# A graph U-Net's last full-graph convolution, split into kept features and spread rows

### What does this kernel compute?

```python
def _gcn(x, A, W, b):
    n = A.shape[0]
    Ah = A + 2.0 * jnp.eye(n, dtype=A.dtype)
    deg = Ah.sum(axis=1)
    d_safe = jnp.where(deg > 0, deg, 1.0)
    dn = jnp.where(deg > 0, jax.lax.rsqrt(d_safe), 0.0)
    An = dn[:, None] * Ah * dn[None, :]
    return An @ (x @ W) + b
...
x = _bn(jax.nn.relu(_gcn(x, adj, conv_w[0], conv_b[0])), bn_g[0], bn_b[0])
xs, adjs, perms = ([x], [adj], [])
for i in range(1, DEPTH + 1):                    # DEPTH = 3: 1024, 512, 256 nodes
    A2 = _augment(A)                             # (A + I) @ (A + I), diagonal cleared
    x, A, perm = _topk_pool(x, A2, pool_w[i - 1])
    x = _bn(jax.nn.relu(_gcn(x, A, conv_w[i], conv_b[i])), bn_g[i], bn_b[i])
    ...
for i in range(DEPTH):
    j = DEPTH - 1 - i
    res, Aj, perm = (xs[j], adjs[j], perms[j])
    up = jnp.zeros_like(res).at[perm].set(x)
    x = res + up
    x = _gcn(x, Aj, conv_w[DEPTH + 1 + i], conv_b[DEPTH + 1 + i])
    if i < DEPTH - 1:
        x = jax.nn.relu(x)
    x = _bn(x, bn_g[DEPTH + 1 + i], bn_b[DEPTH + 1 + i])
...
# the block behind it (the fourth)
support = adj @ input
h = jnp.concatenate([input, support], axis=1)
return h @ weight
```

### Which lines change?

Conv6 is computed as a sum of two products. Kept features: `res0 @ W6` is formed at level 0 (`kept`), scaled, split into two f16 parts, and written to DRAM. It is read back into `y6_back`, and its product with the adjacency (`skip`, 192 matmuls) is made in pieces, by `skip_product(n)`, at the places where `idle_product` stood from level 1 on. The adjacency comes for this in eight slabs of 512 columns (2 MB each, three buffers). Spread rows: conv5's result is multiplied by W6 without being spread, and its 1024 rows meet the 1024 adjacency rows gathered by `perm[0]` (`kept_rows`): 8 x 3 x 4 matmuls. `upnat0`, `upin0` and the rank rows of level 0 are gone. The diagonal of the DRAM copies is overwritten with the value plus 2, which the last weight difference takes off again (-2 in place of -1). The adjacency parts for the last block's product are read back later, the high part's passes before the low part's.

```diff
-RANKS_BEFORE = {3: 2, 4: 1, 5: 0}
+RANKS_BEFORE = {3: 2, 4: 1}
...
+        y6_back = [view(big, 48 + 4 * j, [16, P], F16) for j in range(2)]
+        slabs = [view(big, 16 * s, [16, 512], F16) for s in range(3)]
+        kept_rows = [[view(big, (64 if r < 6 else -16) + 8 * r + 4 * j, [N0], F16) for j in range(2)] for r in range(8)]
...
-                    5: {2 * q: [("rankrow", q)] for q in range(4)}}[g].get(n, [])
+                    5: {2 * q: [("dnrow0b", q)] for q in range(4)}}[g].get(n, [])
...   SyncE, in rows_out(l), behind the a1T_rows stores
+                    if l == 1 and c == 0:
+                        for q in range(4):
+                            bk.wait_read(sp, "kept", q)
+                        sp.dma_start(y6_dram, view(mid, 16, [2 * N0], F16)).then_inc(sem("kept_out"), 16)
+                    if l == 1 and c == 6:
+                        two_on_diagonal()
+                if l == 1:
+                    for half in range(2):
+                        bk.wait_full(sp, f"sel0_7_{half}")
+                    sp.wait_ge(sem("kept_out"), 16)
+                    sp.dma_start(view(big, 48, [2 * N0], F16), y6_dram).then_inc(sem("kept_back"), 16)
+                    sp.wait_ge(sem("two_out"), 32)
+                    for n in range(3):
+                        slab_in(n)
                 for rt in range(TL[l]):
                     for q in range(QL[l]):
                         bk.wait_read(sp, f"nat{l}_{rt}_{q}")
...
+            def slab_in(n):
+
+                q, j = n // 2, n % 2
+                if n >= 3:
+                    slab_free(sp, n - 3)
+                sp.dma_start(slabs[n % 3],
+                             atp_dram[j][:, q * 512:(q + 1) * 512].rearrange("(t p) k -> p t k", p=P))\
+                    .then_inc(sem(f"slab_in{n % 3}"), 16)
+
+            pay_out(0)
+            rows_out(1)
+            slab_in(3)
+            pay_out(1)
+            slab_in(4)
             rows_out(2)
+            slab_in(5)
+            slab_in(6)
             pay_out(2)
-
-            for c in range(TL[3]):
-                bk.wait_full(sp, f"sel2_{c}")
-            for jt in range(0, 12, 4):
-                at_lo_in(jt)
-
-            bk.wait_full(sp, "upin0", 3)
-            at_lo_in(12)
+            slab_in(7)
...
+            slab_free(sp, 7)
+            for jt in (0, 4, 12):
+                at_hi_in(jt)
+            bk.wait_full(sp, "y6", 1)
+            at_lo_in(12)
+            for q in range(4):
+                bk.wait_full(sp, "conv6", q)
+            at_hi_in(8)
+            for jt in (0, 4, 8):
+                at_lo_in(jt)
...   GpSimd
             gather_features(0)
+            pool.wait_ge(sem("dny_out"), 16)
+            for r in range(8):
+                gather(dny_kept[:, r:r + 1], dny_dram, p0(r), sem("dny_kept"))
...
+            for r in range(8):
+                if r == 6:
+                    slab_free(pool, 5)
+                for j in range(2):
+                    gather(kept_rows[r][j], atp_dram[j], p0(r), sem(f"kept_rows{r // 2}"))
...   VectorE, conv(6)
+                    for q in range(4):
+                        sl = slice(q * 512, (q + 1) * 512)
+                        bk.wait_read(dve, "skip", q)
+                        bk.wait_read(dve, stage_dn, q)
+                        V.tensor_tensor(res0[:, sl], res0[:, sl], dn_row[0][:, sl], ALU.mult)\
+                            .then_inc(sem("skip_scaled"), 1)
...
                     if g == 6:
-                        V.tensor_scalar(z, z, cols[:, g:g + 1], None, ALU.add).then_inc(sem("z"), 1)
+                        dve.wait_ge(sem("skip_scaled"), q + 1)
+                        V.scalar_tensor_tensor(z, z, cols[:, g:g + 1], res0[:, sl], ALU.add, ALU.add)\
+                            .then_inc(sem("z"), 1)
...   TensorE
+            def skip_product(n):
+
+                for i in range(skip_done[0], min(skip_done[0] + n, 192)):
+                    q, step = divmod(i, 48)
+                    low = step >= 32
+                    slab = 2 * q + low
+                    k, y = (step - 32, 0) if low else divmod(step, 2)
+                    if i == 0:
+                        pe.wait_ge(sem("kept_back"), 16)
+                    if step == 0:
+                        bk.wait_free(pe, "skip", q)
+                    if step in (0, 32):
+                        pe.wait_ge(sem(f"slab_in{slab % 3}"), 16 * (slab // 3 + 1))
+                    ins = T.matmul(ps[:, bk.bank("skip", q), :], y6_back[y][:, k, :], slabs[slab % 3][:, k, :],
+                                   start=step == 0, stop=step == 47, skip_group_check=True)
...
+            def kept_product(y):
+
+                for q in range(2):
+                    y(q)
+                idle_product("conv6", 0, 5)
...
+                def step(r, q):
+                    pe.wait_ge(sem(f"kept_rows{r // 2}"), 64)
+                    for n, (j, xx) in enumerate(both):
+                        ins = T.matmul(ps[:, q, :], xx[:, r, :], kept_rows[r][j][:, q * 512:(q + 1) * 512],
+                                       start=r == 0 and n == 0, stop=r == 7 and n == 2, skip_group_check=True)
...
-                idle_product(f"score{l}", 0, 20 if l == 0 else 18 if l == 1 else 14)
+                if l == 0:
+                    idle_product("score0", 0, 20)
+                else:
+                    skip_product((0, 18, 14)[l])
...
+            for q in range(4):
+                bk.wait_free(pe, "kept", q)
+                for t in chunk_tiles(0, q):
+                    ins = T.matmul(aux("kept", q)[:, blk(t)], res0[:, t * P:(t + 1) * P], cw[:, 6, :],
+                                   start=True, stop=True)
+                bk.filled(ins, "kept", q)
             for rt in range(4):
                 if rt == 0:
-                    idle_product("selL0_0", 0, 24)
+                    idle_product("selL0_0", 0, 14)
...
-            for g, l in ((3, 2), (4, 1), (5, 0)):
-                idle_product(f"upnat{l}", 0, 14 if l == 2 else 18)
+            for g, l in ((3, 2), (4, 1)):
+                skip_product(14 if l == 2 else 18)
...
+            skip_product(192 - skip_done[0])
+            idle_product("y6", 0, 8)
+            conv(6, lambda q: pe.wait_ge(*at("bn", 5, q + 1)))
```

More of the change, by code:

```diff
@@ L247, in graph_stack_kernel @@
         diag_col = sb("diag_col", [P, 16])
+        diag_two = sb("diag_two", [P, 16])
+        diag_parts = sb("diag_parts", [P, 2, 16], F16)
+        dny_kept = sb("dny_kept", [P, 8])
         full = [sem(f"bank{b}_full") for b in range(8)]
@@ L287, in plan_gcn @@
                 bk.plan(f"rowsum{g}", 1)
-            for c in range(q):
+            for c in range(2 if g == 6 else q):
                 if g == 0:
@@ L302, in plan_gcn @@
                             bk.plan(f"nat{GL[g]}_{i[0]}_{i[1]}", 1)
+                        elif kind == "dnrow0b":
+                            bk.plan("dnrow0b", 1, first=i[0])
                         else:
@@ L308, in plan_pool @@
             bk.plan(f"scol{l}", 1)
-            bk.plan(f"rank{l}", 1, [3])
+            bk.plan(f"rank{l}", 1, [1 if l else 3])
             for t in range(TL[l]):
@@ L317, in graph_stack_kernel @@
         plan_pool(0)
+        bk.plan("kept", 4)
         for rt in range(4):
@@ L361, in graph_stack_kernel @@
             "x_hi": [(s, 4) for s in (1, 3)], "x_lo": [(s, 4) for s in (1, 3)],
-            "y_hi": [(0, 4), (6, 16)], "z": [(g, QL[GL[g]]) for g in convs],
+            "y_hi": [(0, 4), (6, 8)], "z": [(g, QL[GL[g]]) for g in convs],
             "bn_mv": [(g, 1) for g in convs], "bn_std": [(g, 1) for g in convs],
@@ L437, in turned, with slab_free @@
             return sem(f"b_turned{c % 3}"), 32 * (c // 3 + (1 if c % 3 == 2 else 0))
+        def slab_free(eng, n):
+            if n % 2:
+                bk.wait_full(eng, "skip", n // 2)
+            else:
+                eng.wait_ge(sem("slab_used"), n // 2 + 1)
         def sel_read(eng, l, c):
@@ L530, in turned_rows, with at_hi_in @@
                     sp.dma_start_transpose(sel_b[c % 3][j], b_ring[c % 2][j]).then_inc(sem(f"b_turned{c % 3}"), 16)
[L532 to L539, removed]
+            def at_hi_in(jt):
                 sp.dma_start(at_hi[:, jt:jt + 4, :],
@@ L542, in _, with two_on_diagonal @@
                     .then_inc(sem("at_hi_back"), 16)
+            def two_on_diagonal():
+                sp.wait_ge(sem("diag_two"), 1)
+                for r in range(2):
+                    sp.wait_ge(sem(f"b_in{r}"), 32 * 4)
+                for j in range(2):
+                    sp.dma_start(diagonal(atp_dram[j]), diag_parts[:, j, :].unsqueeze(2),
+                                 allow_slow_non_contiguous=True).then_inc(sem("two_out"), 16)
+            def slab_in(n):
[10 more added lines that the diff above has]
+            slab_in(4)
             rows_out(2)
+            slab_in(5)
+            slab_in(6)
             pay_out(2)
-            for c in range(TL[3]):
```

(125 more changed lines are left out.)

53 lines of the change are left out of this document (29 added, 24 removed).

### Where does the old version spend its time?

How to read it: one execution, slowest core, us unless ns; L and a number is a source line. 1 busy time by engine, 2 the same in 40 slices (tenths; PEclk the granted TensorE clock), 3 DMA queues, 4 the chain that set the end, 5 groups by cost and what they waited for, 6 DMA issues and landing times.

```text
span 763.5 us, 10322 instructions
## 1 busy us (share of the span) xinstructions
PE 727.0 (95%) x3784; PEld 390.3 (51%) x3784; DVE 263.5 (35%) x704; ACT 214.9 (28%) x418; POOL 146.4 (19%) x132
## 2 busy tenths in 40 slices
PE   8999999999989798999999999889989999999998
PEld 4555654565545554444444466444545444545455
DVE  4777674143475532000000011512233434115601
ACT  4866622222056432010000023520323220112311
POOL 3999800000024250210110000240030000000000
PEclk9999999999999999999999999999999999999999
DMA  8655199998003944654550004178528001100001
GB/s 310 221 191 198 69 401 405 334 330 276 1 1 105 410 145 86 142 161 110 138 137 27 27 28 166 61 253 344 209 76 328 3 0 55 56 1 7 1 1 55
DMA packets 58359, 112.11 MB, mean 147 GB/s; under 512 B 31064, under 2 KB 40176, under 8 KB 54992
## 3 DMA queue, kind: packets, MB, share of 16 engines
q1 hardware_dynamic: 52944, 88.64, 34.4%
q0 software_dynamic: 5376, 22.94, 8.7%
HBM read 75.12 MB, written 46.93 MB: 160 GB/s over the span
## 4 chain that ended last, share of the span: by engine, by line
PE 78%; DVE 9%; ACT 5%; DMA 4%; issue 2%; POOL 1%; POOLq 0%; DVEq 0%; ACTq 0%; SPq 0%
PE ps L1696 22%; PE ps L1431 19%; PE ps L1388 7%; PE ps L1595 5%; PE ps L1769 4%; PE ps L1384 4%; PE ps L1344 4%; PE ps L1351 2%; PE ps L1790 2%; PE ps L1544 2%; PE ps L1417 1%; ACT mid L851 1%; DMA big<-adj_unit,perm 1%; PE ps L1507 1%; PE ps L1624 1%
## 5 line engine op out<-in xcount | busy, mean ns | idle before, releaser
L1431 PE MATMUL ps<-big,mid 128*128 128x512 f16 (+1 forms) x768 | 170.5, 379 | 2.5 <-DVE mid L995 1.7
L1696 PE MATMUL ps<-big 128*128 (+1 forms) x768 | 166.7, 379 | 4.5 <-DVE big L1248 2.5
L1696 PEld LDWEIGHTS ps<-big 128*128 (+1 forms) x768 | 74.9, 98 | 94.3 <-issue 5.0
L1431 PEld LDWEIGHTS ps<-big,mid 128*128 128x128 f16 (+1 forms) x768 | 74.6, 98 | 91.8 <-issue 7.8
L709 ACT ACTIVATE mid<-ps 128x512 f32<-128x512 f32 (+2 forms) x53 | 30.1, 591 | 242.1 <-PE ps L1696 139.5
L1351 PE MATMUL ps<-ident,ones 128*128 128x512 f16 x392 | 95.1, 386 | 3.0 <-POOL plus_s L574 2.5
L1351 PEld LDWEIGHTS ps<-ident,ones 128*128 128x128 f16 x392 | 37.2, 99 | 43.0 <-issue 4.8
L1012 DVE SCALAR_TENSOR_TENSOR big<-ps,big 128x512 f16<-128x512 f32 x64 | 41.9, 687 | 23.8 <-ACT big L745 23.4
L1388 PE MATMUL ps<-mid 128*128 128x512 f32 x96 | 49.1, 594 | 0.0
L604 POOL TENSOR_TENSOR mid<-mid 128x2048 f32<-128x2048 f32 x10 | 45.3, 4531 | 0.0
L745 ACT ACTIVATE big<-ps 128x512 f16<-128x512 f32 x64 | 36.6, 595 | 23.3 <-PE ps L1384 23.2
(11 more groups left out here) (207 smaller groups left out, 757.7 us busy)
## 6 DMA issues: line engine op xcount, KB each, us to landing
adjT_part<-big SPq DMA_DIRECT2D x8, 2048.0 KB, 21.8
big<-adjT_part SPq DMA_DIRECT2D x8, 2048.0 KB, 12.9
mid<-in_adj SPq DMA_DIRECT2D x12, 1024.0 KB, 4.9
res<-in_adj SPq DMA_DIRECT2D x4, 1024.0 KB, 4.8
a1T_rows<-mid SPq DMA_DIRECT2D x8, 512.0 KB, 2.6
a_rows<-big SPq DMA_DIRECT2D x8, 512.0 KB, 2.7
x_nat<-in_x SPq DMA_DIRECT2D x4, 256.0 KB, 5.7
features<-mid SPq DMA_DIRECT2D x1, 1024.0 KB, 26.0
```

Source lines behind the costliest of these rows:

```text
L1431: ins = T.matmul(ps[:, q, :], xx[:, k, :], atp[j][:, k, q * 512:(q + 1) * 512], start=start and n == 0, stop=stop and n == len(pairs) - 1, ...
L1696: ins = T.matmul(ps[:, bk.bank(f"sel0_{c}_{half}"), :], sel_b[c % 3][jb][:, k, :], sel_l[jl][:, k, half * 512:(half + 1) * 512], start=sta ...
```

### How long did it take before?

| | us |
|---|---|
| median of 3 runs (764.25 to 767.32) | 766.25 |
| the profiled execution's own time | 765.24 |
| its span | 763.5 |
| TensorE matmul busy | 727.0 (95%) |
| VectorE busy | 263.5 (35%) |
| ScalarE busy | 214.9 (28%) |
| GpSimd busy | 146.4 (19%) |
| granted TensorE clock | 0.998 |
| moved by DMA | 112.11 MB, mean 147 GB/s |

### What was predicted before the run?

Near the change, TensorE and short hand-overs to VectorE and ScalarE were taken as one serial chain. From 766 us, 43 gained in the tail and 18 given back make about 741 us, 8 times in 10 between 727 and 755.

### Faster or slower?

Faster: a run takes 3.4% less time than it did.

The changed kernel takes 739.95 us (median of 4 runs, 738.95 to 740.75) against 765.67 us before (4 runs, 764.25 to 767.32): a ratio of 0.9663, 95% interval 0.9639 to 0.9686. A second set of runs gave 739.63 against 766.42 us, ratio 0.9644 (0.9603 to 0.9685).

What follows compares the result with a forecast made beforehand.

Steps and rivals of the forecast that it cites:

- tail, conv5's output to conv6's statistics: After conv5: two chunks of y, two roundings and 96 matmuls replace turning, spreading and the whole-adjacency product; gain about 43 us.
- level 0, kept product: At level 0: forming the kept product was to cost 1 us.
- conv1, stores behind 7 MB of loads: At conv1: three slabs and kept products queue ahead of level 1's natural rows, stalling ScalarE's copies and conv1 5 us.
- level 1, gathers beside slabs: At level 1: slabs 3 and 4 run against the row gathers TensorE waits for, costing 6 us.
- level 2, slabs beside the features: At level 2: slabs 5 and 6 were to cost 3 us.
- conv5, f32 scale rows for f16 rank rows: At conv5: carrying four f32 scale rows in place of f16 rank rows was to cost 3 us.
- The other side: Late slabs stall TensorE at every level, gathers take twice as long: over 45 us back, about 770 us; slower 0.05.

### Why was the prediction right?

I forecast 741 us, as 43 us gained in the tail less 18 us given back. Measured were 739.95 us before any experiment, and the terms one by one:

| term | forecast, us | by the two profiles, us |
|---|---|---|
| tail, conv5's output to conv6's statistics | -43 | -42.5 |
| level 0, kept product | +1 | +1.6 |
| conv1, stores behind 7 MB of loads | +5 | +3.5 (+4.4 in a second profile) |
| level 1, gathers beside slabs | +6 | +5.0 (+4.0) |
| level 2, slabs beside the features | +3 | +3.4 (+2.3) |
| conv5, f32 scale rows for f16 rank rows | +3 | +2.6 |

The rest of the 24.5 us between the spans, about 2 us the other way, is 1.2 us lost in the same instructions ahead of level 0's scores (a second execution of the changed kernel came there 0.8 us earlier than the old one) and small differences in between. That the total came within about 1 us is therefore partly luck: the terms given back came to 16.1 us against 18, and 2 us that no term had made up for it.

**The main cause.** The kernel is 26 us faster because 192 of the last convolution's matmuls run in places where TensorE had run products that nobody used, and the tail is left with 96. It is not that work was saved: 64 spreading and 192 full products became 192 and 96, 32 more of the same width. Of the 42.5 us by which the tail is shorter, the 160 products that left it are about 35 us at 217 ns each (an estimate); the rest are the turning, hand-overs and smaller products that stood between them. With all 192 pieces moved to behind conv5 and idle products back in their places the kernel took 782.2 us, 42.2 more than the changed kernel and about 15 more than the one before; 10 of it are waits for slabs that came late there, and without them it would still be slower than before. With no slab loaded at all, the pieces still in their places, conv1 up to level 1's scores took 27.18 us, exactly as before the change, and neither of the stretches at levels 1 and 2 was more than 0.2 us longer: in those places the matmuls are free.

**The tail's size was forecast from rows.** Two chunks of y, two roundings, and 96 matmuls at the 217 ns that 64 of them had taken: the 96 took 20.88 us, and the statistics came 30.6 us after conv5's output against 30.2 forecast.

**What was given back is transfers, as forecast.** With slabs 3 to 7 not loaded, the stretch from level 1's scores to its first selection product was 29.0 us against 34.9 in the changed kernel and 29.9 before it, and level 2's stretch was 31.2 against 34.7 and 31.4. With the first three slabs and the kept products left out too, 6.0 us more came back; conv1 up to level 1's scores was 6.6 us shorter. The Trainium skill says the same of the engines: in "DMA: Bandwidth & Descriptors", section "Issuing engines are not separate DMA queues", transfers issued by SyncE and by GpSimd run on the same 16 engines and interleave. This trace agrees: while slabs and gathers were both under way the engines' share was 1.06 to 1.09, at 368 to 387 GB/s.

**Where the reasons were incomplete.** For level 2 the forecast named slabs running against other transfers, and that is most of the loss: the last gathered rows came 17.9 us after level 2's scores (16.9 in a second profile, where the granted clock did not fall on the way) where they had come after 15.3. The store of the pooled features landed 8.2 us after its issue, behind a slab, and 3.0 before the change; that wait is the one that ended last, but it held TensorE for only 0.4 us. So issuing the store first could not return the 3 us: slab 5 then left 11.8 us later counted from the scores, two slabs ran beside the gathers, the rows came after 18.5 us, and the stretch grew to 36.5 us. There the granted clock also fell, to a mean of 0.51 from 584 to 590 us, and 16 selection products took 5.06 us in place of 3.62.

The forecast had no term for the clock, yet part of the price of the transfers was paid in it. At level 1 the granted clock was 0.72 from 518 to 524 us after the change, where it was 1.00 before, and turning the last two sets of gathered rows took 3.60 us for 16 products, which take 1.91 at full clock. For conv1 the forecast named only the stores. Its 5 us were 3.5 in one profile and 4.4 in another of the same kernel, and 6.6 and 6.7 in two variants that differ from it only at later points (slabs 3 to 7 left out; level 2's store moved ahead of its slabs); in these two the clock was 0.54 and 0.52 from 475 to 482 us, behind ScalarE's wait for the stores, and in the first profile 1.00. With no slab loaded neither the wait nor that fall was there. What decided how long the clock had been low before that, around the row sums that precede conv1, stays open.

**The other side.** The forecast's way to a slower kernel, slabs so late that the pieces stall TensorE at every level, did not occur in their scattered places (TensorE stood idle 0.0 us before the 192 pieces); it did when they stood together, where 192 matmuls of 41.7 us took 51.9 us.

### What carries over to other kernels?

Products that keep TensorE busy in waits are room for real work: find a linear part of a later result whose inputs are known early, and cut it into pieces of the same shape as those products. Cost the operands' transfers, not the matmuls: look at which stores, gathers and buffers are under way in each wait that gets a piece, since that is where the price appears (here 11 to 12 us in two profiles, against 42 of matmuls). Before a store is moved ahead of a load in one queue, check when each can be issued at all, and how long the engine that matters really waits for it: the wait that ends last can hide another that ends just before it.

### What was not expected of the hardware?

The slabs, whose rows are 1 KB, moved at 348 to 356 GB/s with the DMA engines full (455 to 465 us after the change), while the same 2 MB in rows of 4 KB moved at 410 to 414 GB/s (678 to 690 us in the same execution). That the length of the rows is the cause was not tested.

Around level 1's row sums (matmuls of one column) the granted clock fell from its level of 2.4 to that of 1.2 GHz in every profile, while TensorE counted as busy throughout (2.00 of 2.00 us in each window from 446 to 450 us). By the means of windows of 2 us it was low for about 3 us in four of the seven profiles, 7 us in two and 10 us in the first one after the change. The longer fall did not lengthen the kernel by as much, because conv1 then waited less for its stores (7.0 us of ScalarE, against 9.3 and 9.5 behind two of the falls of 3 us). Where ScalarE waited 8.2 to 9.5 us for them (four profiles) the clock fell again behind that wait, to a mean of 0.52 to 0.76 from 475 to 482 us; where it waited 7.0 us or not at all (three profiles) the mean was 1.00.
